# Odd-even merges with rows kept by ScalarE copies, a root in two halves and weights squared by ScalarE, in the head mixer of a four-stage sequence kernel

## What was changed

The bitonic network becomes Batcher's odd-even merge sort, still ten steps, from S through U, V and C1 (called W, in the sort's row order) and ending in U. Rows that a step leaves alone aren't compared. Where such a row has to be in the next step's buffer, ACT copies it (three copies). The threshold's add, clip, root and subtraction run as two halves of 512 elements. The weights are made tile by tile: DVE makes the first tile whole, and for the other three it only scales and subtracts, and ACT clips (Relu) and squares.

```diff
+            act.wait_ge(*sort_step(0, sorted_to[4, 4]))
+            nc.scalar.copy(rows(U, 8)[:, :, 1::5], rows(W, 8)[:, :, 1::5]).then_inc(S_kept.sem, 1)
+            act.wait_ge(*sort_step(0, sorted_to[8, 8]))
+            pairs = lambda t: t[:].rearrange("p (c l) r -> p c (l r)", l=2)[:, 1::5, :]
+            nc.scalar.copy(pairs(U), pairs(V)).then_inc(S_kept.sem, 1)
+            nc.scalar.copy(U[:, 0::G - 1, :], V[:, 0::G - 1, :]).then_inc(S_kept.sem, 1)
...
-            act.wait_ge(*delta_made(0, 1))
-            nc.scalar.activation(C3[:], C3[:], ACT.Sqrt).then_inc(root_made.sem, 1)
+            for z, half in enumerate(halves):
+                act.wait_ge(*delta_made(0, z + 1))
+                nc.scalar.activation(C3[:, half], C3[:, half], ACT.Sqrt).then_inc(root_made.sem, 1)
+            for n, j in enumerate(SHARES):
+                if n >= ON_VECTOR:
+                    act.wait_ge(*dve_step(0, STEPS - CH + n + 1))
+                    share = S[:, :, j * H:(j + 1) * H]
+                    nc.scalar.activation(share, share, ACT.Relu).then_inc(clipped.sem, 1)
+                    act.wait_ge(*clipped(0, n - ON_VECTOR + 1))
+                    nc.scalar.activation(share, share, ACT.Square).then_inc(attn_made.sem, 1)
...
-            for size in (2, 4, 8, 16):
-                j = size // 2
-                while j:
-                    for up in (0, 1) if size < G else (0,):
...
-                        order.free(tt(v(dst, up), v(src, 0), v(src, 1), ALU.max))
-                        order.free(tt(v(dst, 1 - up), v(src, 0), v(src, 1), ALU.min))
-                    order.settle()
-                    src, dst = dst, (V if dst is U else U)
-                    j //= 2
+            def side(t, p, k, z):
+                edge = 0 if k == p else k
+                return rows(t, 2 * p)[:, :, edge:2 * p - edge, :].rearrange("p b (c z l) r -> p b c z (l r)", z=2, l=k)[:, :, :, z, :]
+
+            def merge(p, k, src, dst):
+                lo, hi = (side(src, p, k, z) for z in range(2))
+                order.free(tt(side(dst, p, k, 0), lo, hi, ALU.max))
+                order.free(tt(side(dst, p, k, 1), lo, hi, ALU.min))
+                order.settle()
...
+            merge(1, 1, S, U)
+            merge(2, 2, U, V)
+            merge(2, 1, V, U)
+            quads = lambda t, z: t[:].rearrange("p (b z s) r -> p b z s r", z=2, s=4)[:, :, z]
+            for src, own in ((V, slice(0, 4, 3)), (U, slice(1, 3))):
+                lo, hi = (quads(src, z)[:, :, own, :] for z in range(2))
+                order.free(tt(quads(W, 0)[:, :, own, :], lo, hi, ALU.max))
+                order.free(tt(quads(W, 1)[:, :, own, :], lo, hi, ALU.min))
+            order.settle()
+            merge(4, 2, W, U)
+            dve.wait_ge(*S_kept(0, SUMS + 1))
+            merge(4, 1, U, W)
+            merge(8, 8, W, V)
+            merge(8, 4, V, U)
+            dve.wait_ge(*S_kept(0, SUMS + 2))
+            merge(8, 2, U, V)
+            merge(8, 1, V, U)
+            dve.wait_ge(*S_kept(0, SUMS + 3))
...
-            link(tt(sums, sums, C3[:], ALU.add))
-            ts(C3[:], sums, 0.0, None, ALU.max).then_inc(delta_made.sem, 1)
+            for half in halves:
+                link(tt(sums[:, half], sums[:, half], C3[:, half], ALU.add))
+                ts(C3[:, half], sums[:, half], 0.0, None, ALU.max).then_inc(delta_made.sem, 1)
             dve.wait_ge(*summed(0, 1))
-            dve.wait_ge(*root_made(0, 1))
-            link(tt(C2[:], C1[:], C3[:], ALU.subtract))
+            for z, half in enumerate(halves):
+                dve.wait_ge(*root_made(0, z + 1))
+                link.free(tt(C2[:, half], C1[:, half], C3[:, half], ALU.subtract))
+            dve.wait_ge(*dve_step(0, link.n))
...
-            link(fused(S[:], S[:], SCALE, bc(tau[:], 1, G), ALU.mult, ALU.subtract))
-            fused(S[:], S[:], 0.0, S[:], ALU.max, ALU.mult).then_inc(attn_made.sem, 1)
-            dve.wait_ge(*attn_made(0, 1))
+            for n, j in enumerate(SHARES):
+                share = S[:, :, j * H:(j + 1) * H]
+                link.free(fused(share, share, SCALE, bc(tau[:, j * H:(j + 1) * H], 1, G), ALU.mult, ALU.subtract))
+                if n < ON_VECTOR:
+                    dve.wait_ge(*dve_step(0, link.n))
+                    fused(share, share, 0.0, share, ALU.max, ALU.mult).then_inc(attn_made.sem, 1)
 
             for n, j in enumerate(ORDER):
...
+                dve.wait_ge(*attn_made(0, n + 1))
                 v = qkv[:, j, 2 * E:3 * E].rearrange("p (g d) -> p g d", d=D)
```

More of the change, by code:

```diff
@@ L202, in head_mixer @@
         folds = sum(SCORE_FOLDS.values()) + sum(MIX_FOLDS.values())
-        SORT, STEPS = 32, 10
+        MERGES = ((1, 1), (2, 2), (2, 1), (4, 4), (4, 2), (4, 1), (8, 8), (8, 4), (8, 2), (8, 1))
+        sorted_to = {merge: 2 * (n + 1) + (2 if n >= 3 else 0) for n, merge in enumerate(MERGES)}
+        SORT, STEPS = sorted_to[MERGES[-1]], 11 + CH
+        ON_VECTOR, SUMS = 1, sum(SCORE_FOLDS[j] < D.bit_length() - 1 for j in ORDER)
+        SHARES = ORDER
+        halves = [slice(z * R // 2, (z + 1) * R // 2) for z in range(2)]
         (masked, xT_made, xT_kept, qkv_made, qkv_kept, pairs_made, S_made, S_kept, z_made, squared, summed, sum_squared,
-         delta_made, root_made, attn_made, o_made, var_made, rstd_made, fold_step, sort_step, dve_step, f_step, x_normed), signals = m.signals(
-            masked=1, xT_made=CH, xT_kept=CH, qkv_made=CH, qkv_kept=CH, pairs_made=2 * CH, S_made=CH, S_kept=CH,
-            z_made=1, squared=1, summed=1, sum_squared=1, delta_made=1, root_made=1, attn_made=1, o_made=CH, var_made=1, rstd_made=1,
+         delta_made, root_made, clipped, attn_made, o_made, var_made, rstd_made, fold_step, sort_step, dve_step, f_step, x_normed), signals = m.signals(
+            masked=1, xT_made=CH, xT_kept=CH, qkv_made=CH, qkv_kept=CH, pairs_made=2 * CH, S_made=CH, S_kept=SUMS + 3,
+            z_made=1, squared=1, summed=1, sum_squared=1, delta_made=2, root_made=2, clipped=CH - ON_VECTOR, attn_made=CH, o_made=CH, var_made=1, rstd_made=1,
             fold_step=folds, sort_step=SORT, dve_step=STEPS, f_step=2 * CH, x_normed=CH)
@@ L212, in reduced, with rows @@
             return SCORE_FOLDS[j] < D.bit_length() - 1
+        W = C1[:].rearrange("p r g -> p (r g)").rearrange("p (g r) -> p g r", g=G)
+        def rows(t, n):
+            return t[:].rearrange("p (b s) r -> p b s r", s=n)
         @block.sync
@@ L346, in _ @@
             order = Chain(dve, sort_step, 0)
-            src, dst = S, U
-            for size in (2, 4, 8, 16):
-                j = size // 2
-                while j:
-                    for up in (0, 1) if size < G else (0,):
-                        v = lambda t, hi: (t[:].rearrange("p (a u b z l) r -> p a u b z (l r)", u=2, b=size // (2 * j), z=2, l=j)[:, :, up, :, hi, :]
-                                           if size < G else
-                                           t[:].rearrange("p (b z l) r -> p b z (l r)", z=2, l=j)[:, :, hi, :])
-                        order.free(tt(v(dst, up), v(src, 0), v(src, 1), ALU.max))
-                        order.free(tt(v(dst, 1 - up), v(src, 0), v(src, 1), ALU.min))
-                    order.settle()
-                    src, dst = dst, (V if dst is U else U)
-                    j //= 2
@@ L360, in _ @@
-            assert src is V and order.n == SORT, order.n
+            def side(t, p, k, z):
[6 more added lines that the diff above has]
+                order.settle()
+                assert order.n + 3 * SORT + 1 == sort_step(0, sorted_to[p, k])[1]
@@ L362, in _ @@
+            merge(4, 2, W, U)
[7 more added lines that the diff above has]
+            dve.wait_ge(*S_kept(0, SUMS + 3))
+            assert order.n == SORT, order.n
             flat = lambda t: t[:].rearrange("p a b -> p (a b)")
-            sums = U[:].rearrange("p a b -> p (a b)").rearrange("p (r g) -> p r g", g=G)
@@ L364, in _ @@
-            link(ts(top[:], V[:, 0, :], SCALE, None, ALU.mult))
-            fused(Z[:].rearrange("p r g -> p g r"), V[:], SCALE, bc(top[:], 1, G), ALU.mult, ALU.subtract).then_inc(z_made.sem, 1)
+            sums = V[:].rearrange("p a b -> p (a b)").rearrange("p (r g) -> p r g", g=G)
+            link(ts(top[:], U[:, 0, :], SCALE, None, ALU.mult))
+            fused(Z[:].rearrange("p r g -> p g r"), U[:], SCALE, bc(top[:], 1, G), ALU.mult, ALU.subtract).then_inc(z_made.sem, 1)
             dve.wait_ge(runs_made, 2)
@@ L370, in _ @@
             dve.wait_ge(*squared(0, 1))
-            link(nc.vector.tensor_tensor_scan(flat(U), flat(runs), flat(C2), 0.0, ALU.mult, ALU.add))
+            link(nc.vector.tensor_tensor_scan(flat(V), flat(runs), flat(C2), 0.0, ALU.mult, ALU.add))
             link(fused(sums, sums, -1.0, bc(negk[:], 1, R), ALU.add, ALU.mult))
             dve.wait_ge(*sum_squared(0, 1))
-            link(tt(sums, sums, C3[:], ALU.add))
-            ts(C3[:], sums, 0.0, None, ALU.max).then_inc(delta_made.sem, 1)
```

(9 more changed lines are left out.)

## The computation

```python
def entmax15(x, axis=-1):
    x = x / 2.0
    x = x - jnp.max(x, axis=axis, keepdims=True)
    xs = -jnp.sort(-x, axis=axis)
    k = jnp.arange(1, n + 1, dtype=x.dtype)          # n = 16
    cum = jnp.cumsum(xs, axis=axis)
    cumsq = jnp.cumsum(xs * xs, axis=axis)
    mean = cum / k
    ss = cumsq - cum * mean
    delta = jnp.clip((1.0 - ss) / k, 0.0)
    tau = mean - jnp.sqrt(delta)
    k_star = jnp.sum((tau <= xs).astype(jnp.int32), axis=axis, keepdims=True) - 1
    tau_star = jnp.take_along_axis(tau, k_star, axis=axis)
    return jnp.square(jnp.clip(x - tau_star, 0.0))

x = (y_de * mask).reshape(c, t, HEADS, PER_DIM)      # 16 heads of 8
q, k_, v = x @ Wq.T + bq, x @ Wk.T + bk, x @ Wv.T + bv
scores = jnp.einsum('cthd,ctgd->cthg', q, k_) * scale
out = jnp.einsum('cthg,ctgd->cthd', entmax15(scores), v)
...
x = _layernorm(x + _L0_attn_ref(x, ...), axis=-1)    # stage 1
x = _layernorm(x + _L0_ffn_ref(x, ...), axis=-1)     # stage 2: six layers of local attention and ffn
x = _layernorm(x + _L1_attn_ref(x, ...), axis=-1)    # stage 3
x = _layernorm(x + _L1_ffn_ref(x, ...), axis=-1)     # stage 4: attention and mixture of experts
```

## The kernel as it stood

| | |
|---|---|
| time, median of 3 runs | 747.4 us (744.42 to 748.56) |
| the profiled execution | 751.39 us, with a span of 749.6 us on its slowest core |
| spans of the eight cores | 735.8 to 749.6 us, granted PE clock 0.925 to 0.905 |
| busy share of the span | PE 84%, DVE 79%, ACT 63%, POOL 58% |
| 0 to 33 us | DVE busy 21.3 us, PE 22.9 us |
| 33 to 50 us | DVE busy 15.4 us, PE 0, ACT 4.5 us, granted clock 0.50 |
| 50 to 70 us | DVE busy 19.5 us, PE 10.2 us, ACT 0, granted clock 0.61 |
| 70 to 90 us (stage 2 begins) | DVE busy 7.7 us, PE 11.4 us, granted clock 0.74 |

### Profiler output for the unedited kernel

The page is one execution under the profiler, slowest core; times in us unless marked ns, Lnnn a source line. Parts: engine busy times, 40 slices in busy tenths (PEclk is TensorE's granted clock), DMA queues, the critical chain, the costliest instruction groups (busy, mean ns, idle before and its releaser), DMA issues. The chain is left out here.

```text
span 749.6 us, 16838 instructions; the slowest of 8 cores (735.8 to 749.6 us)
## 1 busy us (share of the span) xinstructions
PE 627.8 (84%) x6072; PEld 394.7 (53%) x6072; DVE 595.3 (79%) x1231; ACT 471.7 (63%) x982; POOL 438.2 (58%) x511
## 2 busy tenths in 40 slices
PE   9207569999989999999999999998846678797995
PEld 6207236665656565656565656565623244355564
DVE  3997579998979899988998999888688887742435
ACT  2020469797959797979797888888424655462210
POOL 4000798978886979788888888797123525420000
PEclk8757799999999999999999999999885799997887
DMA  6600201010611041106010601010510000000000
GB/s 160 193 0 0 60 2 51 1 51 1 146 52 52 1 146 52 51 1 179 18 51 2 195 8 45 21 31 13 168 42 1 2 1 1 3 2 1 0 1 14
DMA packets 34403, 34.10 MB, mean 45 GB/s; under 512 B 6545, under 2 KB 26770, under 8 KB 34322
## 3 DMA queue, kind: packets, MB, share of 16 engines
q1 hardware_dynamic: 33600, 32.69, 15.5%
q10 hardware_dynamic: 722, 0.35, 0.3%
HBM read 21.75 MB, written 0.26 MB: 29 GB/s over the span
## 5 line engine op out<-in xcount | busy, mean ns | idle before, releaser
L672 POOL TENSOR_TENSOR stack_t<-stack_qc,stack_sinq 128x256 f32<-128x256 f32 x192 | 146.3, 783 | 50.3 <-ACT stack_qc L701 50.3
L666 POOL TENSOR_TENSOR stack_rn<-stack_ss,all_neg_half 128x8 f32<-128x8 f32 x96 | 162.1, 1688 | 12.4 <-DVE stack_ss L875 12.4
L764 PE MATMUL stack_q_ps<-early_wqk,stack_XT 128*128 128x512 f32 x192 | 104.7, 631 | 2.3 <-DVE stack_qk L894 2.3
L716 ACT COPY early_QT<-stack_tr_ps 64x256 f32<-64x256 f32 x192 | 70.6, 367 | 47.9 <-PE stack_tr_ps L776 42.9
L875 DVE TENSOR_REDUCE stack_ss<-stack_sq 128x8 f32<-128x512 f32 x96 | 65.0, 677 | 8.9 <-ACT stack_sq L697 8.9
L697 ACT ACTIVATE stack_sq<-stack_q_ps 128x512 f32<-128x512 f32 x96 | 58.3, 607 | 19.6 <-PE stack_q_ps L764 19.5
L776 PEld LDWEIGHTS stack_tr_ps<-all_first_ident,stack_qk 128*128 128x128 f32 x384 | 44.6, 143 | 48.4 <-DVE stack_qk L894 29.6
L776 PE MATMUL stack_tr_ps<-all_first_ident,stack_qk 128*128 128x128 f32 x384 | 60.9, 282 | 9.2 <-DVE stack_qk L894 9.0
L677 POOL TENSOR_TENSOR stack_t<-stack_t 128x512 f32<-128x512 f32 x48 | 61.1, 1272 | 2.5 <-DVE stack_t L883 0.8
L701 ACT COPY stack_qc<-stack_q_ps 128x512 f32<-128x512 f32 x96 | 57.1, 595 | 2.9 <-PE stack_q_ps L764 1.4
L789 PEld LDWEIGHTS stack_s_ps<-early_KT,early_QT 128*64 128x64 f32 x1536 | 48.7, 138 | 17.5 <-issue 17.5
(11 more groups left out here) (316 smaller groups left out, 1462.5 us busy)
## 6 DMA issues: line engine op xcount, KB each, us to landing
stack_V<-stack_V SPq DMA_DIRECT2D x24, 384.0 KB, 3.4
early_wqk<-in_wqkv SPq DMA_DIRECT2D x12, 512.0 KB, 6.3
early_wv<-in_wqkv SPq DMA_DIRECT2D x6, 512.0 KB, 7.6
early_wo<-in_wo SPq DMA_DIRECT2D x6, 512.0 KB, 9.7
early_w<-in_w SPq DMA_DIRECT2D x6, 341.0 KB, 8.7
stack_V<-stack_V SPq DMA_DIRECT2D x24, 64.0 KB, 3.2
early_w<-in_w SPq DMA_DIRECT2D x6, 192.0 KB, 6.8
early_wqk<-in_moe_w_g SPq DMA_DIRECT2D x1, 1024.0 KB, 8.8
```

Of the source, the lines that this page charges most:

```text
L666: pool.tensor_tensor(rn[:, n, :], ss[:, n, :], neg_half[:, 0:8], ALU.pow).then_inc(rn_made.sem, 1)
L672: last = pool.tensor_tensor(o, x, s, ALU.mult)
L716: copy(QT[rows, 2 * g:2 * g + 2, 4 * t:4 * t + 4, h, :], tr_ps[rows, 0:2, :].rearrange("p c (w x) -> p c w x", x=W))
L764: mm(bank(i, step, n)[:], hT(n % 2), wqk[:, p, n // 2].rearrange("p c n -> p (c n)"), start=True, stop=True) \
```

## Measured

New time over old: 0.9925, so faster.

| | before | after |
|---|---|---|
| time, median of 14 runs each, taken side by side | 747.76 us | 742.81 us |
| ratio | | 0.9925, 95% interval 0.9902 to 0.9948 |
| the profiled execution | 751.39 us, span 749.6 us | 739.97 us, span 738.2 us |
| spans of the eight cores | 735.8 to 749.6 us | 731.7 to 738.2 us |
| DVE, first comparison to first product | 33.09 us | 28.64 us |

What follows compares the result with a forecast made beforehand. The prediction took DVE alone to bound the mixer from the scores to the first product. Savings of 2.9 (sort), 0.75 (root) and 0.7 (weights) sum to 4.35 us, giving 743.1 us, range 739.8 to 746.6 us.

Steps and rivals of the forecast that it cites:

- What bounds the kernel there: Mixer, scores to first product: DVE alone bounds it while PE stands still 35.33 us; DVE's savings should arrive at the end.
- The sort, 2.9 us: DVE's sort in the mixer: the new network costs 11.2 us instead of 14.12, 2.9 us less.
- The copies, nothing: ACT's row copies beside the sort: each hides behind a DVE step of about 0.8 us, so none is counted.
- The root, 0.75 us: Threshold's add, clip, root and subtraction: in halves about 3.65 us instead of 4.4, 0.75 us less.
- The weights, 0.7 us: Weights before the first product: five quarter-size instructions need about 1.8 us instead of 2.52, 0.7 us less.
- a table load before Relu: ACT's Relu and Square of a tile, under 1 us, fit behind a product of over 2 us even with this load.
- The sum, 4.35 us: Whole mixer: 2.9 for the sort, 0.75 for the root and 0.7 for the weights, which gives 743.1 us.
- the spread of the cores, 13.8 us: Later stages: a shifted start meeting PE's clock worse could give about 748 us, 750 at most; slower had chance 0.04.
- PE's clock in the mixer: PE's restart after the shorter pause: at the same low clock, so nothing more was expected from it.

## Looking back

### Why the prediction was right

**What bounds the kernel there.** The prediction said that DVE alone bounds the mixer between the scores and the first product, and that what it saves arrives at the end. The runs show the first exactly and the second within their noise. With the change DVE's way from the first comparison to the first product fell from 33.09 to 28.64 us, and PE, which waited 35.33 us for that product, waits 31.49 us. Stage 2 started at 72.9 us instead of 77.3. Stage 4's first accumulation of the experts came 4.6 us earlier, and 4.8 in a second execution (means of 8 cores). With 10.6 us of comparisons added to the changed kernel, stage 2 started 10.6 us later, and the kernel took 1.34% of its time more, 10.0 us (some 6.7 to 13.3). The main cause of the gain is this shorter DVE chain: 4.45 us of the measured 5.6 (3.9 to 7.3).

**The sort, 2.9 us.** It took 11.16 us instead of 14.12, 2.96 us less; with the new sort alone in the kernel stage 2 started 3.0 us earlier, and the time fell by 2.6 us (0.3 to 4.9). The estimate took a cost per element and a cost per instruction from the two forms seen before (0.42 us for 256 elements, 0.69 for 512), and put the new forms between them: the 384-element comparison took 0.56 us and the 448-element one 0.62. The Trainium skill ("VectorE: DVE Perf Modes", in the section on SBUF-source operations that pay a fixed extra latency) has (N+151)/0.96 ns for an fp32 addition of two tensors; the estimate by it is 0.56 us at 384 elements and 0.62 at 448. For the max and min of this sort the trace agrees, with 0.56 and 0.62. Ten steps stayed ten steps. What fell is the count of elements compared, from 10240 to 8064 per partition over all instructions, and the count of instructions, from 32 to 22.

**The copies, nothing.** The prediction let each ACT copy hide behind a step of DVE of about 0.8 us. They took 0.41, 0.41 and 0.29 us. The first two were over about 0.4 us before their rows were read, the third over 2 us before.

**The root, 0.75 us.** 4.41 us became 3.63, 0.78 us less. Two half roots take 1.26 us where the whole one took 1.06, and that costs nothing, since DVE hardly stands still for them: of its 1.19 us of waiting 0.78 were saved, and the other 0.41 went to the extra instructions and to a rest of waiting of some 0.17 us before the second subtraction.

**The weights, 0.7 us.** 2.52 us became 1.81, 0.71 us less. ACT needed about 0.8 us for Relu and Square of a tile, against 2.3 us for a product of DVE. The prediction allowed for a table load before Relu, and none came. The Trainium skill ("ScalarE: Activation LUTs", in the section on table sets) says that cheap functions such as relu appear in every set. For Relu the trace agrees: after the load for the root, 1.28 us, no other load stands before the six Relu and Square instructions.

**The sum, 4.35 us.** The trace has 4.45 us. The kernel took 742.8 us where 743.1 was predicted. That it came so near is luck in part, as the interval of the gain alone is 3.4 us wide and the prediction started from a median of 3 runs. The two measured gains are 5.6 us (3.9 to 7.3) and 5.9 us (3.8 to 8.0), so the gain itself may be over a microsecond larger than the sum. Whether it is, and where that would come from, stays open. A clock that the change always keeps up isn't the source: one profiled execution with the change had no core at a granted clock of 0.81 in the last stage, the next one had six. That the change makes 0.81 somewhat rarer is neither shown nor excluded.

**What it didn't see.** The prediction held the spread of the cores, 13.8 us, for a matter of the granted clock in later stages, and only as a way for the kernel to be unlucky. For 6.3 us of it that was right, and it is one thing, which the windows view of two cores would have shown: from the first accumulation of the experts to the end a core takes 38.3 to 38.7 us, or 44.6 to 45.0 us when its clock is 0.81. Six of eight cores had that in the profiled execution before, which makes 6.0 of the 11.4 us between the spans of the slowest core before and after, where the mixer explains 4.2. The other 7.4 us of the spread lie between the start of stage 2 and that accumulation (620.0 us on the quickest core, 627.4 on the slowest), where both cores had no long stretch at 0.81; their cause stays open. The prediction also expected nothing from PE's clock in the mixer. The first tile's 32 matmuls took 5.30 us on one core and 6.55 us on another of the same execution, so cores enter stage 2 up to 1.8 us apart (71.9 to 73.7 us), and a single core's start of stage 2 is no measure of the change.

### What to carry to other kernels

Where one engine works without a gap and the others wait for it, cost its new instructions one by one from the forms already in the trace, the closing wait of each step included; here that gave 4.35 us where the trace then had 4.45. Work that has to stay in order beside that engine (rows copied, a root, a clip) was free on an idle engine as long as it ended before the step that reads it, and splitting one instruction into two hides a hand-over between engines at the price of an instruction. Compare such a change on the stretch where it acts: the spans of two profiled executions differed by 11.4 us for a change that took 4.45 us off the mixer.

### What the runs showed of the hardware

A third clock level. Beside the two levels of PE's granted clock (1.0 and 0.5 of 2.4 GHz) there is one of 0.81. It came most often in the experts' stage, where PE runs its matmuls almost without a gap, and held until they ended: 136 matmuls kept PE busy 33.7 us instead of 27.6. There it came in pairs of cores: 0 to 5 before, none in the first execution with the change, 2 to 7 with the sort alone, 2 to 7 with the root and the weights alone, 4 and 5 with 10.6 us added, 0 and 1 with 4.0 us added, 0, 1 and 4 to 7 with the change once more. It isn't bound to that stage. With the root and the weights alone, cores 0 and 1 had it for over 130 us of stage 2 and lost it while the matmuls went on, and with 10.6 us added cores 0 to 3 had it in parts of the 110 us before the experts' first accumulation. In both cases these cores ran the last stretch at full clock. These are core 0 of either:

```profile
112.00:244.00 132.00, 131.12 (x1198) 0.81 0.16 45
```

```profile
666.00:684.00 18.00, 17.49 (x191) 0.81 0.01 2
```

When the clock rises. After some 31 us in which PE stood still its clock is 0.5, and it goes up at a moment that differs from core to core. With the change, cores 5 and 3 of one execution, in the view of windows from 53 us:

```profile
53.00:60.00 7.00, 4.57 (x27) 0.61 0.00 0
60.00:72.00 12.00, 7.75 (x70) 1.00 0.00 0
```

```profile
53.00:60.00 7.00, 4.07 (x19) 0.50 0.00 0
60.00:72.00 12.00, 9.40 (x77) 0.93 0.00 0
```

PE of core 5 started on its first product at 55.43 us, that of core 3 at 55.93. Core 5 was at full clock before 60 us, core 3 only after it, and their first tiles took these times in the timeline:

```profile
55.43 5.30 PE L332 MATMUL mix_qkv_ps<-mix_prod,all_first_ident 128*128 128x128 f32 x32 [30.98 <-DVE mix_prod L342]
```

```profile
55.93 6.55 PE L332 MATMUL mix_qkv_ps<-mix_prod,all_first_ident 128*128 128x128 f32 x32 [31.36 <-DVE mix_prod L342]
```
